# The quantum attention of a two-layer kernel is cut in two behind its square root, with the second part a round later

### What does this kernel compute?

```python
x = L0_attn_query                       # (32, 256, 128)
x = x + L0_attn(layernorm(x))           # "quantum" attention over the 8 heads of one row
x = x + L0_ffn(layernorm(x))            # silu(x Wg) * (x Wu), then Wd, hidden 384
x = x + L1_attn(layernorm(x))           # causal softmax attention, 16 heads of 8
x = x + L1_ffn(layernorm(x))            # 8 experts, each takes its 64 best rows of a sequence

def L0_attn(x):                         # per row, heads i, j of 8, d of 16
    q, k, v = split(x @ W_qkv.T + b_qkv)
    q, k, v = each head divided by its norm, times exp(1j * phase[d])
    for depth in range(3): q, k = gates between neighbouring heads
    for c in range(4):                  # circuits
        scores = abs(einsum('sid,sjd->sij', conj(qa), ka) * phase)**2 / 4
        amps = sqrt(softmax(scores) + 1e-12)
        weighted = einsum('sij,sjd->sid', amps, vq) * (phase of the sum of v)
        final += sup_w[c] * clip(abs(weighted), 1e-6, 1) * exp(1j * angle(weighted))
    return real(final) @ W_out.T + b_out
```

### Which lines change?

C ends at the amplitudes. What came behind them (weighted sums, magnitude and clip, output projection, x1) is a new stage F, which runs in the next round, the round in which B works on the same sequence. The second bank of `pa`, now `c_bank`, belongs to F alone: the two halves of the weighted sums take it one after the other, and the output projection after them. The first bank, `ab_bank`, serves A and B alone: A's QKV product is made one tile at a time, with a Square and a Copy for each, and the feed-forward one chunk of 128 hidden columns at a time. The orders of all four engines are new. `mag` and `clipped` lie elsewhere in the arena, the load of x0 comes a round later, and a few waits follow suit.

```diff
-DVE_C_STEPS = 18
-DVE_B_STEPS = 12
+DVE_C_STEPS = 16
+DVE_F_STEPS = 2
+DVE_B_STEPS = 13
 DVE_D_STEPS = 8
 
 
 
 
 POOL_START = "A7"
-ACT_START = "A3S1A3"
-PE_START = "S2A1S1A1S1"
+ACT_START = "A3S1A4"
+PE_START = "S2A1S1A2S1"
 DVE_START = "S1A2S5A2S2A2S1A2S1A2S1A2S1A2S1A2S1A1S1"
-POOL_ORDER = "A1C1B1C1A2C1A4D1B1D1"
-ACT_ORDER = "E7A1E1A1E3A1B1E6B1E6B1E5A1C1E2C1E4C1A1E3B1E3A1D1C1D1C1D1B1D1"
-PE_ORDER = "E4A1E1A1E3B1E7B1E12B1E3B1D3C2D2C1"
-DVE_ORDER = "C1A1C1A1C2B1C1B1E2C2A1C1E1C1E1C1A1C1E1C2E1C1A1C3E1A1C3A2B1E1B1A3B2A1D2B1A1D3A1B1A1B1C4D2A1D2A1C1"
+POOL_ORDER = "A1C1F1B1C1A5D1A1B1D1"
+ACT_ORDER = "E2F1E5A1E2F1A1E1A1E5A1E3B1E2B1E2B1E4C1E4A1E2B1E1C1E5A1E1C1E1B1D1A1D2B1D1"
+PE_ORDER = "F1E3F1E1A1E1A1E2F1E1A1E6B1E1B1E7B1E8B1D3B1D2"
+DVE_ORDER = "C2A1F2A1C5E1C1F2E1C1E1C1F1B2A2E1C1E1C3E1C2B1C1E1B1A4B1E1A1C3A1B1A2D2A1B2D3B3A1D2A2D1A1D1"
...
+        ab_bank, c_bank = pa[:, 0, :], pa[:, 1, :]
...
-            v.wait_ge(S("a_sq"), b + 1)
+            v.wait_ge(S("a_sq"), 2 * b + 2)
...
+            assert count_c[0] == DVE_C_STEPS, count_c[0]
+            yield
+
+        def vector_f(v, b):
+            count_f[0] = 0
             for h in range(2):
                 yield from vector_clip(v, b, h)
                 yield
@@ -631,8 +638,9 @@
             if not (isinstance(b, int) and b == 0):
                 v.wait_ge(S("x2_ready"), b)
                 v.wait_ge(S("b_xn"), 4 * b - 2)
-            v.tensor_tensor(x1[:, :, :], x0[:, :, :], pa[:, :, 0:128], ALU.add).then_inc(S("x1_ready"), 1)
-            assert count_c[0] == DVE_C_STEPS, count_c[0]
+            v.tensor_tensor(x1[:, :, :], x0[:, :, :], c_bank[:, 0:256].rearrange("p (t n) -> p t n", t=T), ALU.add)\
+                .then_inc(S("x1_ready"), 1)
+            assert count_f[0] == DVE_F_STEPS, count_f[0]
...
-            act.activation(xnt_a[0:E - 1, :].rearrange("p (t n) -> p t n", t=T), pa[0:E - 1, :, 384:512], ACT.Copy)\
-                .then_inc(S("a_xnts"), 1)
-            yield
-            act.wait_ge(S("a_qkv"), b + 1)
-            if not (isinstance(b, int) and b == 0):
-                act.wait_ge(S("a_venc"), b)
-            act.activation(qkv_sq[:, :].rearrange("p (t n) -> p t n", t=T), pa[:, :, 0:384], ACT.Square).then_inc(S("a_sq"), 1)
-            act.activation(qkv[:, :, :], pa[:, :, 0:384], ACT.Copy).then_inc(S("a_qkvb"), 1)
-            yield
+            act.activation(xnt_a[0:E - 1, :], ab_bank[0:E - 1, 0:256], ACT.Copy).then_inc(S("a_xnts"), 1)
+            yield
+            for t in range(T):
+                if t == 0 and not (isinstance(b, int) and b == 0):
+                    act.wait_ge(S("a_venc"), b)
+                act.wait_ge(S("a_qkv"), 2 * b + t + 1)
+                act.activation(qkv_sq[:, t * 384:t * 384 + 384], ab_bank[:, 0:384], ACT.Square).then_inc(S("a_sq"), 1)
+                act.activation(qkv[:, t, :], ab_bank[:, 0:384], ACT.Copy).then_inc(S("a_qkvb"), 1)
+                yield
...
+        def scalar_f(act, b):
             for h in range(2):
                 act.wait_ge(S("a_wsum"), 2 * b + h + 1)
-                act.activation(mag[:, h, :], pa[:, h, :], ACT.Abs).then_inc(S("a_mag"), 1)
+                act.activation(mag[:, h, :], c_bank, ACT.Abs).then_inc(S("a_mag"), 1)
                 yield
 
         def tensor_a(pe, b):
-            if not (isinstance(b, int) and b < 2):
-                pe.wait_ge(S("x1_ready"), b - 1)
+            if not (isinstance(b, int) and b < 3):
+                pe.wait_ge(S("x2_ready"), b - 2)
             pe.wait_ge(S("a_xn"), 2 * b + 2)
             for t in range(T):
-                mm = pe.transpose(pa[:, t, 384:512], xn_a[:, t, :], ident[:, :])
+                mm = pe.transpose(ab_bank[:, t * P:t * P + P], xn_a[:, t, :], ident[:, :])
             mm.then_inc(S("a_xnt"), 1)
             yield
             pe.wait_ge(S("a_xnts"), b + 1)
             for t in range(T):
-                mm = pe.matmul(pa[:, t, 0:384], xnt_a[:, t * P:t * P + P], w_qkv_t[:, :], start=True, stop=True)
-            mm.then_inc(S("a_qkv"), 1)
-            yield
-
-        def tensor_c(pe, b):
-            if not (isinstance(b, int) and b == B - 1):
-                pe.wait_ge(S("a_qkvb"), b + 2)
+                if t:
+                    pe.wait_ge(S("a_qkvb"), 2 * b + t)
+                pe.matmul(ab_bank[:, 0:384], xnt_a[:, t * P:t * P + P], w_qkv_t[:, :], start=True, stop=True).then_inc(S("a_qkv"), 1)
+                yield
+
+        def tensor_f(pe, b):
             if not (isinstance(b, int) and b == 0):
-                pe.wait_ge(S("x2_ready"), b)
+                pe.wait_ge(S("x1_ready"), b)
             pe.wait_ge(S("v_spread"), 16 * XG * b + 16 * XG)
             pe.wait_ge(S("amps_spread"), 16 * b + 16)
             columns = lambda a: a.rearrange("p (t d g x) -> p g x t d", t=T, d=DQ, g=NGRP // 2)
             for h in range(2):
+                if h:
+                    pe.wait_ge(S("a_clip"), 2 * b + 1)
                 for g in range(NGRP // 2):
                     n = NGRP // 2 * h + g
                     of_row = v_diag[:, n, :].rearrange("p (x t d) -> p x t d", t=T, d=HD)
                     for q in range(NQ):
-                        mm = pe.matmul(columns(pa[32 * q:32 * q + 32, h, :])[:, g, :, :, :],
+                        mm = pe.matmul(columns(c_bank[32 * q:32 * q + 32, :])[:, g, :, :, :],
                                        amps_t[:, n, :], of_row[:, :, :, DQ * q:DQ * q + DQ], start=True, stop=True)
                 mm.then_inc(S("a_wsum"), 1)
                 yield
             pe.wait_ge(S("a_clip"), 2 * b + 2)
             for t in range(T):
                 for d in range(DQ):
-                    mm = pe.matmul(pa[:, t, 0:128], clipped[:, t * DQ + d, :], w_out_t[:, d, :], start=(d == 0), stop=(d == DQ - 1))
+                    mm = pe.matmul(c_bank[:, t * P:t * P + P], clipped[:, t * DQ + d, :], w_out_t[:, d, :], start=(d == 0), stop=(d == DQ - 1))
             mm.then_inc(S("a_y"), 1)
...
-                v.wait_ge(S("b_tanh"), 2 * b + h + 1)
-                yield from L(v.scalar_tensor_tensor(tanh_g[:, cs, :], tanh_g[:, cs, :], 1.0, pa[:, banks_of, 0:256], ALU.add, ALU.mult))
-                v.tensor_tensor(hid_t[:, cs, :], tanh_g[:, cs, :], pa[:, banks_of, 256:512], ALU.mult).then_inc(S("b_hid"), 1)
+            for c in range(NCH):
+                v.wait_ge(S("b_tanh"), NCH * b + c + 1)
+                yield from L(v.scalar_tensor_tensor(tanh_g[:, c, :], tanh_g[:, c, :], 1.0, ab_bank[:, 0:256], ALU.add, ALU.mult))
+                v.tensor_tensor(hid_t[:, c, :], tanh_g[:, c, :], ab_bank[:, 256:512], ALU.mult).then_inc(S("b_hid"), 1)
                 yield
             v.wait_ge(S("b_ffn"), b + 1)
 
             if not (isinstance(b, int) and b == 0):
                 v.wait_ge(S("x2_kept"), b)
-            v.tensor_tensor(x2[:, :, :], x1[:, :, :], pa[:, 1, 0:256].rearrange("p (t n) -> p t n", t=T), ALU.add)\
+            v.tensor_tensor(x2[:, :, :], x1[:, :, :], ab_bank[:, 0:256].rearrange("p (t n) -> p t n", t=T), ALU.add)\
...
-            act.activation(xnt_b[:, :], pa[:, 0, 0:256], ACT.Copy).then_inc(S("b_xnts"), 1)
-            yield
-            for h, (cs, banks_of) in enumerate(FFN_PARTS):
-                act.wait_ge(S("b_gu"), 2 * b + h + 1)
-                act.activation(tanh_g[:, cs, :], pa[:, banks_of, 0:256], ACT.Tanh, scale=0.5).then_inc(S("b_tanh"), 1)
+            act.activation(xnt_b[:, :], ab_bank[:, 0:256], ACT.Copy).then_inc(S("b_xnts"), 1)
+            yield
+            for c in range(NCH):
+                act.wait_ge(S("b_gu"), NCH * b + c + 1)
+                act.activation(tanh_g[:, c, :], ab_bank[:, 0:256], ACT.Tanh, scale=0.5).then_inc(S("b_tanh"), 1)
...
         def tensor_b(pe, b):
             if not isinstance(b, int):
-                pe.wait_ge(S("a_qkvb"), b + 3)
+                pe.wait_ge(S("a_qkvb"), 2 * b + 6)
             elif b + 3 <= B:
-                pe.wait_ge(S("a_qkvb"), b + 3)
+                pe.wait_ge(S("a_qkvb"), 2 * b + 6)
             pe.wait_ge(S("b_xn"), 4 * b + 2)
-            pe.transpose(pa[:, 0, 0:128], xn_b[:, 0, :], ident[:, :])
-            pe.transpose(pa[:, 0, 128:256], xn_b[:, 1, :], ident[:, :]).then_inc(S("b_xnt"), 1)
+            for t in range(T):
+                mm = pe.transpose(ab_bank[:, t * P:t * P + P], xn_b[:, t, :], ident[:, :])
+            mm.then_inc(S("b_xnt"), 1)
             yield
             pe.wait_ge(S("b_xnts"), b + 1)
             for c in range(NCH):
-                if c == 2:
-                    yield
-                    pe.wait_ge(S("b_hid"), 2 * b + 1)
-                pe.matmul(pa[:, c % 2, 0:256], w_gate_t[:, c * P:c * P + P], xnt_b[:, :], start=True, stop=True)
-                mm = pe.matmul(pa[:, c % 2, 256:512], w_up_t[:, c * P:c * P + P], xnt_b[:, :], start=True, stop=True)
                 if c:
-                    mm.then_inc(S("b_gu"), 1)
+                    pe.wait_ge(S("b_hid"), NCH * b + c)
```

(68 more changed lines are left out.)

### Where does the old version spend its time?

How to read it: one execution, slowest core, us unless ns; L and a number is a source line. 1 busy time by engine, 2 the same in 40 slices (tenths; PEclk the granted TensorE clock), 3 DMA queues, 4 the chain that set the end, 5 groups by cost and what they waited for, 6 DMA issues and landing times.

```text
span 2392.6 us, 42691 instructions
## 1 busy us (share of the span) xinstructions
PE 1692.4 (71%) x14047; PEld 1179.3 (49%) x14047; DVE 1664.2 (70%) x3113; ACT 1287.2 (54%) x2982; POOL 1223.2 (51%) x1169
## 2 busy tenths in 40 slices
PE   2267777777777777777787777777777877967590
PEld 1145555455554555554555555545555544745370
DVE  8888878887888788888878887888888641311020
ACT  2256666666666566666666666666666545423230
POOL 4544444544544444444444444544444215888787
PEclk9868777777778778788878877877777766989795
DMA  3101100000111010000000100100010001233243
GB/s 101 20 19 23 23 22 22 22 22 22 26 25 23 19 25 22 22 22 22 22 22 22 24 22 20 24 22 22 22 24 20 21 10 43 44 43 40 47 36 33
DMA packets 211005, 64.69 MB, mean 27 GB/s; under 512 B 147590, under 2 KB 202767, under 8 KB 210960
## 3 DMA queue, kind: packets, MB, share of 16 engines
q1 hardware_dynamic: 188386, 47.31, 8.6%
q0 software_dynamic: 22528, 16.79, 5.4%
q10 hardware_dynamic: 46, 0.00, 0.0%
HBM read 34.70 MB, written 29.36 MB: 27 GB/s over the span
## 4 chain that ended last, share of the span: by engine, by line
PE 40%; DVE 24%; issue 13%; POOL 13%; ACT 9%; DVEq 1%; DMA 0%; POOLq 0%; ACTq 0%
POOL out_x L1260 7%; PE pb L1048 6%; PE pa L769 5%; DVE arena L823 4%; DVE arena L603 3%; PE pd L1039 3%; PE pa L992 3%; PE pd L1036 3%; POOL arena L1250 2%; PE pa L993 2%; PE pc L1058 2%; POOL arena L498 2%; ACT arena L943 2%; PE pa L1001 2%; PE pd L1033 2%
## 5 line engine op out<-in xcount | busy, mean ns | idle before, releaser
L1048 PE MATMUL pb<-ident,arena 128*128 128x128 f32 x1536 | 331.1, 334 | 206.1 <-ACT arena L943 195.3
L663 POOL TENSOR_TENSOR arena<-arena,neg_half 128x32 f32<-128x32 f32 x64 | 264.9, 4158 | 272.4 <-DVE arena L532 272.4
L1048 PEld LDWEIGHTS pb<-ident,arena 128*128 128x128 f32 x1536 | 203.1, 167 | 365.7 <-ACT arena L936 210.1
L943 ACT ACTIVATE arena<-pb 128x384 f32<-128x384 f32 x512 | 251.8, 492 | 164.6 <-PE pb L1048 161.9
L671 POOL TENSOR_TENSOR arena<-state,c_cross 128x448 f32<-128x448 f32 x128 | 146.6, 1166 | 344.7 <-DVE state L555 217.5
L936 ACT ACTIVATE arena<-pd,arena 128x256 f32<-128x256 f32 x512 | 246.0, 480 | 0.0
L935 ACT ACTIVATE arena<-pd,arena 128x128 f32<-128x128 f32 x512 | 189.5, 370 | 100.0 <-DVE arena L823 97.2
L1260 POOL DMA_INDIRECT out_x<-arena x128 | 202.5, 1582 | 39.0 <-issue 36.9
L495 POOL TENSOR_TENSOR arena<-arena,eps_t 128x2 f32<-128x2 f32 x128 | 47.7, 373 | 308.5 <-DVE arena L856 179.4
L1308 DVE TENSOR_TENSOR arena<-pa,arena 128x512 f32<-128x512 f32 x32 | 22.1, 692 | 251.3 <-PE pa L1349 219.9
L822 DVE TENSOR_REDUCE arena<-pd 128x2 f32<-128x256 f32 x256 | 107.5, 420 | 111.1 <-PE pd L1039 109.1
(11 more groups left out here) (244 smaller groups left out, 4232.7 us busy)
## 6 DMA issues: line engine op xcount, KB each, us to landing
arena<-v_rows_scratch SPq DMA_DIRECT2D x512, 8.0 KB
amps_scratch<-arena SPq DMA_DIRECT2D x32, 256.0 KB, 2.0
arena<-amps_scratch SPq DMA_DIRECT2D x32, 256.0 KB, 3.4
x_land<-in_L_attn_query SPq DMA_DIRECT2D x32, 128.0 KB, 2.2
arena<-in_L_attn_query SPq DMA_DIRECT2D x32, 128.0 KB, 2.1
v_rows_scratch<-arena SPq DMA_DIRECT2D x32, 128.0 KB, 1.9
out_x<-x SPq DMA_DIRECT2D x32, 128.0 KB, 1.8
xn_scratch<-xn_d SPq DMA_DIRECT2D x32, 128.0 KB, 1.8
```

What stands on the lines that cost most here:

```text
L663: g.tensor_tensor(of_tile(rnorm)[:, :, c], of_tile(ssq)[:, :, c], of_tile(neg_half)[:, :, c], ALU.pow).then_inc(S("a_rnorm"), 1)
L943: act.activation(p_t[:, s % 8, :], pb[:, 0:384], ACT.Copy).then_inc(S("b_pt"), 1)
L1048: mm = pe.transpose(pb[:, j * P:j * P + P], p_raw[:, s % 3, j * P:j * P + P], ident[:, :])
```

### How long did it take before?

| | before |
|---|---|
| time, median of 3 (lowest to highest) | 2398.29 us (2395.65 to 2399.3) |
| profiled execution: its own time, span | 2394.4 us, 2392.6 us |
| granted TensorE clock, mean | 0.787 of full speed |
| PE busy | 1692.4 us, 71% |
| DVE (VectorE) busy | 1664.2 us, 70% |
| ACT (ScalarE) busy | 1287.2 us, 54% |
| POOL (GpSimd) busy | 1223.2 us, 51% |
| chain that ended last | PE 40%, DVE 24%, issue 13%, POOL 13%, ACT 9% |

### Faster or slower?

New time over old: 0.964, so faster.

| | before | after |
|---|---|---|
| time, median of 10 (lowest to highest) | 2395.96 us (2388.73 to 2399.3) | 2315.74 us (2292.21 to 2336.1) |
| ratio, 95% interval | | 0.964 (0.9606 to 0.9674) |
| profiled execution, span | 2392.6 us | 2318.5 us |
| granted TensorE clock, mean | 0.787 | 0.785 |
| PE / DVE busy | 1692.4 / 1664.2 us | 1721.1 / 1673.3 us |

The kernel became 80 us faster by the medians. The single runs spread more than before, over 44 us.

A forecast was written before the change was run, and what follows sets the result against it. No engine was taken as full; TensorE's fixed order sets a 57.9 us round, with C's projection alone on the chain before E. Net 1.2 us over some 31 rounds is 37 us: 2398 - 37 = 2361 us, range 2300 to 2428.

The forecast's parts named there:

- Step 1: Between attention output projection and next E: C's 3.48 us projection leaves, 1.4 us of weighted sums comes, perhaps 1.5-2 us remain.
- Step 2: Whole round: the seam's 1.5 to 2 us, with splitting adding about 0.5 us to VectorE and ScalarE each, nets 1.2 us.
- Step 3: Feed-forward and projections in single-bank parts: about 0.5 us more on VectorE and ScalarE each; VectorE's 2.7 us wait has room.
- Step 4: Whole kernel: 1.2 us over some 31 rounds gives 37 us, 2361 us; head and tail keep their number of rounds.
- The rival: Before next E: late x2 opens 2 us gap, chunks wait for VectorE; 1 us a round lost, 2430 us; slower: 0.27.

### Why was the prediction right in direction and too small?

The forecast was 2361 us, 37 us faster, in a range of 2300 to 2428 us; the kernel took 2315.74 us against 2395.96, 80 us faster. The direction and the mechanism named first held: work leaves the seam and goes into waits among the second attention's matmuls. What failed is the size of two terms of the sum. The gain at the seam was put at 1.5 to 2 us a round and measured 2.65, because the norm behind the second attention was taken at its old length. The filling of the pipeline was put at nothing and gave 8.5 us.

**The main cause.** What C did behind its square root (the projection of 3.5 us on TensorE; two clips of 1.1 us and the sum x1 of 0.4 us on VectorE) stood at the seam, between one sequence's second attention (E) and the next, where both engines hang on one chain of small steps. The change put it into the stretch of E, where both engines had waits. Measured over four rounds: in E TensorE works 3.0 us and VectorE 2.4 us more a round, and E became only about 1 us longer, while the seam became 2.7 us shorter. Two pairs of runs support that the waits of E take such work in and the seam doesn't:

- TensorE: made a second time in the kernel after, the projection costs 48 us inside E and 142 us at the seam.
- VectorE: a reduction of 2.28 us more at the end of E costs nothing in the kernel before (2392.84 us) and 51 us in the kernel after (2367.27 us). The waits that it filled before are those the change has filled: VectorE's idle time fell from 10.2 to 8.1 us a round, at the same 49 us of work. TensorE's fell as well, from 14.4 to 11.3 us, so these figures don't say which engine's waits count.

One thing stands beside this cause untested. In one execution most rounds of the kernel after take 54.0, 54.7, 57.9 or 58.8 us with the same instructions; in the two short kinds the granted clock in E has a mean of 0.82, in the two long ones 0.76 and 0.79. The kernel before has no round under 57.9 us except one near the end, and with the projection made twice inside E, or with the extra reduction, the kernel after loses its short rounds too, all but one. How much of the 80 us, or of the 48 and 51, is the clock's part is not known.

**Step 1: the projection leaves the seam, half of the weighted sums comes to it, 1.5 to 2 us remain.** The difference of the two, 3.48 - 1.94 = 1.54 us, is in the trace. The half was put at 1.4 us, the mean of the kernel before; at the seam it took 1.94 us at a granted clock of 0.50, while the same 64 matmuls took 1.15 us at 145.32 us, at 1.00. But the seam shrank by more than that: by 2.70 us in the rounds shown, from the output projection of D (the stage behind the second attention) to the next E. The rest is D's norm on GpSimd: its two longest operations took 0.93 and 1.67 us beside gate operations of VectorE (the addition and the multiplication of stage A's gates), and 0.19 and 0.71 us without. I took the 1.67 us from the row as the operation's own price, though the same line's mean in the same trace was 0.96 us. With one gate operation put back into the norm the first took 0.91 us again. The Trainium skill ("SBUF — State Buffer", section "Who interferes with whom") says that a VectorE instruction with two SBUF inputs contends with a GpSimd instruction that reads SBUF; these traces agree, with 3.09 us for the norm's first four operations beside the gate operations and 1.39 us without.

**Step 2: what the seam gives, less the price of splitting, is what the round gives.** As a sum it was too small: over the 31 rounds the seam fell from 14.38 to 11.73 us and E rose from 44.40 to 45.00, which leaves 2.05 us a round where 1.2 was forecast. As a rule it failed. With both gate operations put back into the norm, the kernel after had the slow norm again and a seam 1.9 us longer, and it still took 2316.85 us (some 11 us slower by the ratio of the runs), because E became 2.3 us shorter. So the shorter norm, which I at first took for the main cause, isn't it in the new arrangement. Every engine's round is its work plus its waits, 49 plus 8.1 us for VectorE, and what counts is the waits over the whole round, not those of one stretch.

**Step 3: splitting into single-bank parts costs about 0.5 us on VectorE and as much on ScalarE.** VectorE's work in a round rose by 0.3 us and ScalarE's fell by 0.1, so the charge was too high as work, while E, which took in the moved work, became 0.6 us longer. I also read VectorE's wait at the end of E, 2.7 us a round, only as room for that charge. It was more: it fell to 0.9 us a round, so the moved clips and the sum x1 found room there.

**Step 4: 1.2 us a round, head and tail unchanged.** The 31 rounds gave 2.05 us each, 63.6 us where 37 were forecast. The filling of the pipeline gave 8.5 us more: in the filling rounds of the kernel before the projection waited 7.0 and 5.1 us for clips that stood behind gate operations in VectorE's order. With nothing changed in the kernel before but that order, the first E started at 138.8 us instead of 147.7.

**The rival: the second sum, x2, comes so late that its norm opens a gap, and the single bank makes each of three chunks of the feed-forward wait for VectorE.** It did not happen as priced. x2's norm is ready about when the first half of the weighted sums ends; in 11 rounds TensorE waited 4.0 us for it. Its waits for VectorE's part of the chunks were 10.9 us in these rounds, where they had been 13.9.

**What the parts are worth alone.** The kernel before, with only its two gate operations moved behind the clips in VectorE's order, took 2335.79 us, 58 us less than the kernel before timed beside it: so much of the 80 us was to be had without dividing the stage or changing a bank. There the gate operations filled VectorE's wait for the projection (17.9 us in 11 rounds became 0.3) and the norm was shorter; which of the two counted there was not parted, nor was the higher granted clock of its profiled execution, 0.807 against 0.787. With three quarters of the projection left out, the kernel before gained 28 us and not the 81 of their length. Either the projection's time alone did not hold its rounds, or the lower clock of these executions (0.76 against 0.78 to 0.79) took a part back; that is open. How much of the 80 us is the division and how much the new orders can't be said, since the division is what makes the orders possible; the gains are not additive. The old orders with the new banks alone were not tried.

### What carries over to other kernels?

In a software pipeline look for the stretch in which every engine hangs on one chain, and for the waits in the others; moving work from the one to the other pays by the waits it fills, and an extra operation of known length, put at the same place in both versions, measures that cheaply. Look at the rounds one by one before reading such a cost, since rounds with the same instructions can differ by more than the operation is long. Don't take the change of one stretch for the change of the round: what an engine does earlier there, it needn't do later. Before dividing a stage, try the order of the fullest engine alone, and compare one instruction's duration with its line's mean, since a longer one points to a neighbour.

### What did the runs show of the hardware?

GpSimd's additions and powers on 128x2 operands took 0.19 and 0.71 us alone and up to 0.93 and 1.67 us while VectorE ran operations on 128x896 with both inputs in SBUF. VectorE's own operations get longer too: in the kernel before, the gate addition took 1.90 us at 1248.21 us, beside a GpSimd operation on 128x448 that began at 1247.58, and 1.09 us at 1259.45, where it began ahead of GpSimd's addition on 128x2.

The same 64 matmuls of the weighted sums took 1.94 us at a granted clock of 0.50 and 1.15 us at 1.00, in one trace. Rounds with the same instructions took from 54.0 to 58.8 us in the kernel after, the shorter ones with the higher mean clock in E. With the projection made a second time they settled at 61.44 us at the seam and at 58.02 us inside E.
